# Ball block: first norms and projections issued in the steps of the stage before it, row factors per batch

**Trace summary.** The page is one execution under the profiler, slowest core; times in us unless marked ns, Lnnn a source line. Parts: engine busy times, 40 slices in busy tenths (PEclk is TensorE's granted clock), DMA queues, the critical chain, the costliest instruction groups (busy, mean ns, idle before and its releaser), DMA issues. The chain is left out here.

```text
span 3721.2 us, 51324 instructions
## 1 busy us (share of the span) xinstructions
PE 3402.1 (91%) x18088; PEld 1908.5 (51%) x18088; DVE 2171.8 (58%) x6384; ACT 1682.4 (45%) x3251; POOL 377.3 (10%) x234
## 2 busy tenths in 40 slices
PE   8999999999995488988899758999999999999998
PEld 3455555555553233444444434555555555555554
DVE  3234334334344556777776547777777777777773
ACT  2333333333331255555556325655555555555552
POOL 0000000000000100111112211111111111111110
PEclk8999999999997698999999879999999999999999
DMA  3110110110002100000000030000000000000000
GB/s 143 54 58 32 38 57 32 38 57 32 32 9 91 39 5 8 8 14 15 9 12 12 10 131 18 17 21 21 21 21 23 22 21 26 27 28 27 21 28 20
DMA packets 77553, 120.48 MB, mean 32 GB/s; under 512 B 10313, under 2 KB 66532, under 8 KB 72050
## 3 DMA queue, kind: packets, MB, share of 16 engines
q1 hardware_dynamic: 77298, 117.20, 9.3%
HBM read 96.16 MB, written 16.83 MB: 30 GB/s over the span
## 5 line engine op out<-in xcount | busy, mean ns | idle before, releaser
L2587 PE MATMUL wps<-w_wqkv,w_hT 128*128 128x512 f32 x768 | 377.4, 616 | 3.2 <-DMA w_wo<-in_wwo 3.2
L2625 PE MATMUL wps<-w_xnT,w_w 128*128 128x512 f32 (+1 forms) x768 | 351.5, 598 | 24.5 <-DVE w_xnT L2450 20.3
L2209 POOL TENSOR_TENSOR w_rn<-w_n,w_mhalf 128x16 f32<-128x16 f32 x64 | 187.4, 2928 | 1095.5 <-DVE w_n L2387 1095.5
L2237 ACT ACTIVATE w_pr<-w_sm,w_nmx,w_rn 128x256 f32<-128x256 f32 (+1 forms) x512 | 286.5, 563 | 10.0 <-DVE w_nmx L2368 9.4
L603 PE MATMUL ps<-xT,rw 128*128 128x512 f32 x512 | 245.5, 602 | 0.0
L2625 PEld LDWEIGHTS wps<-w_xnT,w_w 128*128 128x128 f32 (+1 forms) x768 | 133.2, 178 | 217.3 <-issue 193.7
L619 PE MATMUL ps<-hid,rw 128*128 128x512 f32 x512 | 240.7, 592 | 0.0
L1291 ACT ACTIVATE bb_pr<-bb_ps 128x1024 f32<-128x1024 f32 x128 | 130.7, 1021 | 218.0 <-PE bb_ps L1818 217.3
L2224 ACT ACTIVATE w_pT<-wps 128x512 f32<-128x512 f32 (+1 forms) x128 | 69.6, 544 | 329.0 <-PE wps L2534 329.0
L2587 PEld LDWEIGHTS wps<-w_wqkv,w_hT 128*128 128x128 f32 x768 | 137.5, 192 | 131.8 <-issue 126.7
L2637 PE MATMUL wps<-w_w,w_h2T 128*128 128x256 f32 (+1 forms) x768 | 190.1, 392 | 1.8 <-issue 1.8
(11 more groups left out here) (321 smaller groups left out, 6613.9 us busy)
## 6 DMA issues: line engine op xcount, KB each, us to landing
rw<-in_ew SPq DMA_DIRECT2D x32, 1024.0 KB, 6.7
w_xa<-xs SPq DMA_DIRECT2D x16, 512.0 KB, 3.9
w_xin<-xs SPq DMA_DIRECT2D x64, 128.0 KB, 3.8
xT<-in_xT SPq DMA_DIRECT2D x8, 512.0 KB, 3.7
xres<-in_x SPq DMA_DIRECT2D x32, 128.0 KB, 2.2
x<-x1t SPq DMA_DIRECT2D x32, 128.0 KB, 1.7
b_x<-x SPq DMA_DIRECT2D x1, 4096.0 KB, 14.3
bb_mod<-ada SPq DMA_DIRECT2D x16, 256.0 KB, 3.3
```

The costliest lines, as they stand in the source:

```text
L2209: g.tensor_tensor(rn[:, i % 2, t], n2[:, n % 2, 1], mhalf[:], ALU.pow).then_inc(nr_ok, 1)
L2237: ins = a.activation(pr[:, j, lo:], sm[:, j, lo:], ACT.Exp, bias=nmx[:, G % 2, j:j + 1], scale=rn[:, i % 2, t, h:h + 1], accum_out=rs[:, G ...
L2587: ins = te.matmul(to, hT[:, i % 2, k, t * P:(t + 1) * P], wqkv[:, i // B, k, s * 512:(s + 1) * 512], start=(k == 0), stop=(k == KD - 1))
L2625: ins = te.matmul(to[0:n], w1[:, i // B, k, lo:lo + n], xnT[:, k], start=(k == 0), stop=(k == KD - 1))
```

**Old kernel.**

| | us |
|---|---|
| median of three runs | 3719.34 |
| the profiled execution's own time | 3722.94 |
| its span | 3721.2 |
| PE busy | 3402.1 (91%) |
| DVE busy | 2171.8 (58%) |
| ACT busy | 1682.4 (45%) |
| POOL busy | 377.3 (10%) |

**Task.**

```python
x = x + attn(cond(x, cond_1024, ...), ...)        # stage 1: experts, then attention
x = x + ffn(cond2(x, cond_1024[:, None, :], ...), ...)   # stage 2: cond2, stage 3: ffn

def cond2(x, t_emb, ...):                          # the ball block
    ada = t_emb @ w_ada + b_ada
    sh_msa, sc_msa, g_msa, sh_mlp, sc_mlp, g_mlp = jnp.split(ada, 6, axis=-1)
    residual = x
    xn = layer_norm(logmap0(x))                    # norm, artanh, mean, variance of each row
    xm = expmap0(xn * (1 + sc_msa) + sh_msa)
    q = _to_heads(plin(xm, w_q, b_q))              # plin: expmap0(logmap0(x) @ w + b)
    k = _to_heads(plin(xm, w_k, b_k))
    v = _to_heads(plin(xm, w_v, b_v))
    scores = jnp.einsum('bhqd,bhkd->bhqk', logmap0(q), logmap0(k)) / math.sqrt(HD)
    ...
    x = mobius_add(residual, expmap0(attn_t))
    ...                                            # then a feed-forward of the same kind
```

**Change tried.** The ball block's tensors and steps are made ahead of stage 1, in `ball_parts`, with one function of steps for each engine. Stage 1 calls these functions for ball steps -31 to -2 at the end of its own steps 189 to 218; the ball block runs the steps from -1 on, in one block. The row factors are no longer computed for all 32 tiles together but for each batch, in four steps 31 to 28 ahead of that batch's attention. The modulations are computed in stage 1 at steps 16 to 20, from loads issued at its start. The x1 rows of batches 0 and 1 are loaded at step 100; the others at the start of the ball block. PSUM is shared by both stages, and the last experts' weight buffers (`late`) become q, k, v and u of the first batch. The batches' norms in the ball block's second half use the same functions before and after.

```diff
-def moe_attention(nc, io, x1):
+def moe_attention(nc, io, x1, ball):
...
-        rw1 = sb("rw1", [P, 2, KD, H1])
-        rw2 = sb("rw2", [P, 2, M1, D])
+        rw1 = ball.late[:].rearrange("p (r s k n) -> p r s k n", r=2, s=2, k=KD)[:, :, 0]
+        rw2 = ball.late[:].rearrange("p (r s m d) -> p r s m d", r=2, s=2, m=M1)[:, :, 1]
...
+        ADA = {16: 0, 18: 1, 20: 2}
+        AHEAD = J * B - 3
+
+        def ball_due(G):
+
+            g = ball.STEPS[0] + G - AHEAD
+            return g if G >= AHEAD and g < ball.FIRST_REST else None
...
+            sp.dma_start(ada[:], io["bada"].broadcast_to([B, 6 * D])).then_inc(ld_ada, 16)
+            for n in range(3):
+                sp.dma_start(wada[n][:], io["wada"][:, :, 512 * n:512 * n + 512]).then_inc(ld_ada, 16)
+            for dst, name in ((ball.wqkv, "bwqkv"), (ball.bqkv, "bqkv")):
+                sp.dma_start(dst[:], io[name]).then_inc(ball.ld_w, 16)
...
+                if G == 100:
+                    for s in st_x1:
+                        sp.wait_ge(s, 16 * NT)
+                    sp.dma_start(ball.xa[:], x1[0:2].rearrange("a (t p) d -> p (a t) d", p=P)).then_inc(ball.ld_x0, 16)
...
+                if G == J * B + 2:
+                    pool.wait_ge(o_mm, B * J)
+                    g.memset(ball.zp, 0.0).then_inc(ball.clear_ok, 1)
+                    g.memset(ball.vals[0], 0.0).then_inc(ball.clear_ok, 1)
...
+                if ball_due(G) is not None:
+                    ball_step(ball_due(G))
...
+            def modulations(n):
...
+                for k in range(KD):
+                    ins = te.matmul(ps[0:B, 4 + n % 2], condT[:, k], wada[n][:, k], start=(k == 0), stop=(k == KD - 1))
+                ins.then_inc(ada_mm, 1)
...
-def ball_block(nc, io, x1, xs):
+def ball_parts(nc, io, x1, xs, outer):
...
+    STEPS = range(-LEAD - 10, S * (B - 1) + 60)
...
+    FIRST_REST = -1
...
+        def row_norms(kind, b):
+            if kind == "p1":
+                dve.wait_ge(*((ld_x0, 16) if b < 2 else (ld_x2, 16) if b == 2 else (ld_x3, 16)))
+            c = columns(b)
+            r = slice(b * NT, b * NT + NT)
+            carry_wait()
+            for t in range(NT):
+                n = ch.mark(v.bn_stats(st[:, t], X(b * NT + t)))
+            ch.wait(n)
...
+            if at(G, -31) is not None:
+                row_norms("p1", at(G, -31))
+            if at(G, -30) is not None:
+                row_angles("p1", at(G, -30))
+            if at(G, -29) is not None:
+                row_variances("p2", "p", at(G, -29))
+            if at(G, -28) is not None:
+                row_scales("p2", at(G, -28))
...
+def ball_block(nc, parts):
...
+        STEPS = range(parts.FIRST_REST, parts.STEPS[-1] + 1)
```

More of the change, by code:

```diff
@@ L848, in ball_block @@
     HW = 3 * NH + 3
[L850 to L921, removed]
@@ new lines, in attends, with at, among, tile_due @@
+    def attends(G):
+        return 0 <= G < S * B
+    def at(G, after):
+        b, rest = divmod(G - after, S)
+        return b if rest == 0 and 0 <= b < B else None
+    def among(G, table):
+        for after, what in table.items():
+            if at(G, after) is not None:
+                return at(G, after), what
+        return None
+    def tile_due(G, after):
+        q, rest = divmod(G + LEAD - after, NT)
+        return q if rest == 0 and 0 <= q < NQ else None
+    def group_due(G, after):
+        gg, rest = divmod(G - 4 - after, 4)
+        return gg if rest == 0 and 0 <= gg < G4 * B else None
@@ new lines, in rows_due, with side_jobs @@
+    def rows_due(G):
+        return among(G, {t - 27: t for t in range(NT)})
+    def side_jobs(G):
+        if tile_due(G, 1) is not None:
+            yield "qk", tile_due(G, 1)
+            yield "v", tile_due(G, 1)
+        if tile_due(G, 7) is not None:
+            yield "zq", tile_due(G, 7)
+            yield "zk", tile_due(G, 7)
+        if tile_due(G, 0) is not None:
+            yield "ur", tile_due(G, 0)
+        if group_due(G, 0) is not None:
+            yield "pk", group_due(G, 0)
+        if at(G, 45) is not None:
+            yield "fn", at(G, 45)
+        for p in range(2):
+            if at(G, 18 + p) is not None:
+                yield f"wo{p}", at(G, 18 + p)
+        if at(G, 33) is not None:
+            yield "fu0", at(G, 33)
+            yield "fu1", at(G, 33)
+        if among(G, F1):
+            for m in among(G, F1)[1]:
+                yield f"f{m}", among(G, F1)[0]
+        if among(G, F2):
+            yield f"y{among(G, F2)[1]}", among(G, F2)[0]
+        if group_due(G, 1) is not None:
+            yield "bc", group_due(G, 1)
@@ new lines, in ball_parts, with bank, filled, emptied @@
+    place = {}
+    for G in STEPS:
+        for job in side_jobs(G):
+            place[job] = (RING[len(place) % 3], len(place) // 3)
+    def bank(*job):
+        return ps[:, place[job][0]]
+    def filled(eng, *job):
+        k, n = place[job]
+        eng.wait_ge(full[k], n + 1)
+    def emptied(eng, *job):
+        k, n = place[job]
+        eng.wait_ge(free[k], n + 1)
+    def done(*job):
+        return free[place[job][0]]
+    def roots_asked(G):
+        for kind, after in (("m1", 21), ("n1", 51), ("u2", 31), ("r1", 25), ("r2", 27), ("p1", -31), ("p2", -29), ("n2", 52), ("u", -23), ("m2", 21), ("f", 45)):
+            if at(G, after) is not None:
+                yield kind, at(G, after)
@@ new lines, in ball_parts, with squares_due @@
+    rank = {}
+    for G in STEPS:
+        for asked in roots_asked(G):
+            rank[asked] = len(rank) + 1
+    ROOTED = {"u": -0.5, "m1": -0.5, "m2": 0.5, "r1": 0.5, "r2": -0.5, "u2": -0.5, "f": -0.5, "n1": -0.5, "n2": 0.5, "p1": 0.5, "p2": -0.5}
+    def squares_due(G):
+        if rows_due(G):
+            yield ("u",) + rows_due(G)
+        for p in range(2):
+            if at(G, 19 + p) is not None:
+                for t in (2 * p, 2 * p + 1):
+                    yield "a", at(G, 19 + p), t
+                    yield "w", at(G, 19 + p), t
+        for p in range(2):
+            if at(G, 28 + p) is not None:
+                for t in (2 * p, 2 * p + 1):
+                    yield "u2", at(G, 28 + p), t
+        if among(G, YS):
+            yield ("a2",) + among(G, YS)
+            yield ("w2",) + among(G, YS)
@@ new lines, in ball_parts, with sync_steps, modulation, gates @@
+    summed = {}
+    for G in STEPS:
+        for kind, b, t in squares_due(G):
+            if not (kind == "a" and t % 2):
+                summed[kind, b, t] = len(summed) + 1
+    logged = {}
+    for G in STEPS:
+        for kind, after in (("p", -30), ("r", 26)):
+            if at(G, after) is not None:
+                logged[kind, at(G, after)] = len(logged) + 1
+    def sync_steps(sp):
+        def modulation(f):
+            if f:
+                sp.wait_ge(u_ok, f * NT)
+            sp.dma_start(mod[:, 0], ada_dram[f:f + 1, 0:2 * D].broadcast_to([P, 2 * D]).rearrange("p (s d) -> p s d", s=2)).then_inc(ld_m, 16)
+        def gates(b):
+            if b:
+                sp.wait_ge(w_ok, b * 2)
+            sp.dma_start(gate[:, 0], ada_dram[b:b + 1, 2 * D:3 * D].broadcast_to([P, D])).then_inc(ld_g, 16)
+        def modulation2(b):
+            if b:
+                sp.wait_ge(u2_ok, b * NT)
+            sp.dma_start(mod[:, 1], ada_dram[b:b + 1, 3 * D:5 * D].broadcast_to([P, 2 * D]).rearrange("p (s d) -> p s d", s=2)).then_inc(ld_m2, 16)
+        def gates2(b):
+            if b:
+                sp.wait_ge(w2_ok, b * NT)
+            sp.dma_start(gate[:, 1], ada_dram[b:b + 1, 5 * D:6 * D].broadcast_to([P, D])).then_inc(ld_g2, 16)
+        def step(G):
+            if G == STEPS[0]:
+                sp.wait_ge(ada_st, 16)
+                modulation(0)
+            if G == FIRST_REST:
+                sp.dma_start(xb[:, 0:NT], x1[2].rearrange("(t p) d -> p t d", p=P)).then_inc(ld_x2, 16)
+                sp.dma_start(xb[:, NT:], x1[3:].rearrange("a (t p) d -> p (a t) d", p=P)).then_inc(ld_x3, 16)
+                for dst, name in ((pick, "pick"), (wo, "bwo")):
+                    sp.dma_start(dst[:], io[name]).then_inc(ld_wo, 16)
+                gates(0)
+                modulation2(0)
+                for dst, name in ((wf1, "wf1"), (bf1, "bf1"), (wf2, "wf2"), (bf2, "bf2")):
+                    sp.dma_start(dst[:], io[name]).then_inc(ld_f, 16)
+                gates2(0)
+            f = at(G, -23)
+            if f is not None and f + 1 < B:
+                modulation(f + 1)
+            b = at(G, 21)
+            if b is not None and b + 1 < B:
+                gates(b + 1)
+            b = at(G, 33)
+            if b is not None and b + 1 < B:
+                modulation2(b + 1)
+            b = at(G, 51)
+            if b is not None and b + 1 < B:
+                gates2(b + 1)
+            b = at(G, 56)
+            if b is not None:
+                sp.wait_ge(out_ok, b + 1)
+                sp.dma_start(xs[b].rearrange("(t p) d -> p t d", p=P), wb[:]).then_inc(st_x, 16)
+        return step
```

(72 more changed lines are left out.)

1604 lines of the change are left out of this document (725 added, 879 removed).

**Outcome.** Change in run time: -1.1%.

The changed kernel takes 3675.82 us (median of 4 runs, 3672.91 to 3681.4) where the kernel before takes 3718.41 us beside it: a ratio of 0.9885, 95% interval 0.9868 to 0.9902. That is 42.6 us less, 1.2 us from the forecast of 3677.

A forecast was written before the change was run, and what follows sets the result against it. The prediction took nothing as throughput bound where the change acts: it is a seam. Its terms, -106 + 42 + 18 + 4 = -42 us, gave 3677 us, range 3642 to 3706 us.

The forecast's parts named there:

- the modulation products: Inside the expert stage: the modulation products moved there were forecast to add 4 us.
- the seam: From stage 1's last VectorE operation to the ball block's first score product: 114 us, estimated to fall to 8, removing 106.
- the tail: Stage 1 after its last expert products, from about 1082 us, some 91 us long: forecast to lengthen by 42 us.
- the later row factors: Inside the ball block: six batches compute their own row factors, some 54 us of VectorE work, 18 us on the path.
- 75 end to end: In the tail: moved work laid end to end, not overlapped, would lengthen it by about 75 us.
- The stated reason: In the tail: each queue is in order and every ball step stands behind a tail step, so 42 us was taken.
- the floor: In the tail: 48 + 58 us of VectorE work in 91 us was to lengthen it by at least 15 us.
- The way to end slower that was named: In-order pipelines lock together: tail +75 us, all 54 us of later factors on the path; +27, 3746 us; slower 0.05.

**Why the prediction was right.**

The kernel became 42.6 us faster, 3718.4 to 3675.8 us, because the stretch between stage 1's last tile and the ball block's first score product fell from 114.3 to 2.8 us, by 111.5, while stage 1's tail, which now holds that work, grew by only 49.6 us. The ball block took back 11.0 us and the modulation products 6.0. The forecast was 3677 us, built from four terms: 106 us off for the seam, and 42, 18 and 4 us on for the tail, the later row factors and the modulation products. Each had its sign, and the sizes were off by 2 to 8 us.

- **The seam.** The forecast took 106 us off the 114 us between the last tile and the first score product, leaving 8 for a store, a barrier and the first scores. It measured 114.3 to 2.8 us, so 111.5. Of this, 42.0 us came from dropping a second block with its 4 MB load and the factors of all tiles: with the ball steps set behind the tail, not interleaved, the seam was 72.3 us and the kernel took 3695.1 us. The other part was moved into the tail.
- **The tail.** The forecast gave it 42 us, between a floor of 15, if VectorE's idle time were filled, and 75 end to end. It measured 49.6 us in the profiled pair, one execution of each kernel; end to end, behind the tail, the same steps cost 69.5 us (a seam of 72.3 against 2.8). Two small readings of the forecast were off without weight: the last expert product starts at 1079.7 us, so the tail begins at about 1080 and not 1082 us, and the ball block's opening has 26 steps, not 27. The stated reason, that each in-order queue puts ball work ahead of stage 1 work, is borne out: TensorE's waits for three stage 1 results on VectorE rose from 16.5 to 42.5 us. But the floor was the wrong picture. VectorE was idle 45.8 us in the tail before and 48.0 after, so none of that idle time was filled. Adding 9.5 us of VectorE work to the tail lengthened it by 13.5 us; taking 11.5 us off shortened it by 8.4 and 11.9 in two runs. Part of that is spread: four kernels with the same tail took 140.7 to 145.0 us, with TensorE idle for 47.1 to 47.4 us in each. In TensorE's idle time the added work counted 8.5 us and the removed work 11.8 and 11.2, so nearly in full. Starting five steps earlier or spreading the steps evenly gave 146.3 and 145.4 us, hardly told apart from that spread; pairs of steps gave 146.3 or 153.1 us by their place among the six steps of a tile.
- **What interleaving does hide.** It hides waits. Tail and seam together took 164.7 us end to end and 144.9 interleaved. VectorE's idle time in them fell from 63.1 to 50.2 us, which is 12.8 of the 19.8; the rest is VectorE work of the first ball steps that ran beside the last expert products and did not delay them. A GpSimd operation of 8.5 us put in the place of 11 small VectorE operations lengthened the seam of the kernel before by 14.5 us, where nothing covers it, and shortened the tail of the changed kernel by 8.4 and 11.9 us in two runs, where stage 1 does.
- **The later row factors.** The forecast put 18 us on the path of about 54 us of VectorE work. The ball block grew by 11.0 us in the profiled pair, 7.9 by the mean of nine kernels with the same ball block; with the factors of six batches left out it fell by 10.6 us against that mean. The term was too large by 7 to 10 us. Nor does it show as waiting of TensorE, which was idle for 134.4 us of the ball block without the factors and for 134.9 to 137.2 with them; its same 4078 products took 773.2 us against 778.5 to 786.1, at granted clocks of 0.93 and 0.91 to 0.93. With their logarithm replaced by a copy the block took 915.0 us, inside the spread of equal blocks but for 0.7 us, so the division between ScalarE and VectorE is not settled.
- **The modulation products.** The forecast was 4 us. From the first to the last expert product with the shared weight buffer the stage took 1020.0 us with them and 1014.0 without, so they cost 6.0.

So the sum came within 1.2 us partly by luck. In the profiled pair the seam gave 5.5 us more and the later factors cost 7 us less than forecast, while the tail cost 7.6 and the modulation products 2 us more, and the window layers, which the change does not touch, took 3.4 us more. The way to end slower that was named, the tail growing by the whole 75 us and all 54 us of later work landing on the path, did not come. One half of it did hold: what VectorE does for the ball block in the tail counts nearly in full, and only waits were hidden.

**What to carry to other kernels.**

In this kernel, interleaving two pipelines on in-order engines hid the waits of the one that was moved, not its work on an engine which the other pipeline also waits for; price the latter in full, even where that engine shows half its time idle. So, before or with such a move, take small chained operations off that engine and give them to an idle one: its long latency cost 14.5 us in a serial opening and nothing that shows in an interleaved one. Here the move and the relief were worth 42.6 and 26.0 us apart and 100.3 us together, each against runs of the kernel before beside it.

**What the runs showed of the hardware.**

GpSimd's power operation takes 1.02 us on 4 columns in the ball block (1.39 in the window layers), 5.43 us on 32 and 8.50 us on 51, all on 128 partitions: about 0.16 us a column. VectorE's small operations slow down beside GpSimd's addition of 128x512 tiles, but not beside its power. Both in the changed kernel's ball block, where the 51-column operations take 0.19 to 0.21 us otherwise:

```profile
1482.10 2.68 POOL L1228 TENSOR_TENSOR bb_acc<-bb_acc,bb_fsq 128x512 f32<-128x512 f32 x2 [0.50 <-ACT bb_fsq L1323]
```

```profile
1482.15 0.69 DVE L1499 COPY bb_raw<-ps 128x512 f32<-128x512 f32 x1
1482.76 0.65 DVE L1030 TENSOR_SCALAR b_hf<-b_routh 128x51 f32<-128x51 f32 x1
...
1483.65 1.19 DVE L1035 TENSOR_TENSOR b_hf<-b_hf 128x48 f32<-128x48 f32 x1
```

The copy out of PSUM keeps its 0.69 us; the two operations from SBUF to SBUF stretch to 0.65 and 1.19 us, and they end within 0.1 us of the two additions' ends, at 1483.36 and 1484.77 us. The Trainium skill, page "SBUF — State Buffer", section "SBUF: two separate sides", says that VectorE and GpSimd share one pair of SBUF ports under an exclusive lock, which whichever starts first holds for the whole instruction while the other is blocked; it counts VectorE operations with two SBUF inputs among those that need the shared pair. The stretched rows agree with it. The power operation does not: under one of 8.60 us, in the tail of the kernel that uses it for the head norms, a VectorE product of two 128x512 tiles in SBUF took its usual 0.69 us and started without a gap, as did the two other such products that fell under one in that tail. For this operation the measurement decides.
